# Two 64-row products placed in different row halves, a zero fill on another queue, and more gathers moved ahead in a graph kernel

**Trace summary.** The page is one execution under the profiler, slowest core; times in us unless marked ns, Lnnn a source line. Parts: engine busy times, 40 slices in busy tenths (PEclk is TensorE's granted clock), DMA queues, the critical chain, the costliest instruction groups (busy, mean ns, idle before and its releaser), DMA issues. The chain is left out here.

```text
span 3011.2 us, 60239 instructions
## 1 busy us (share of the span) xinstructions
PE 2548.1 (85%) x13912; PEld 1841.2 (61%) x13912; DVE 1623.8 (54%) x6197; ACT 1131.1 (38%) x2563; POOL 1668.9 (55%) x1779
## 2 busy tenths in 40 slices
PE   1178888888658888869999999999965899999997
PEld 1066666677558888855555555555555677777774
DVE  5466676644756667632222222222265488888886
ACT  0077777740004555532222222222200355555554
POOL 0377777730325421147777777777423466666666
PEclk6578899985559999979999999999965899999998
DMA  9277777753559999974444444444355666666664
GB/s 349 83 199 202 211 208 213 207 164 113 176 160 318 334 321 321 316 215 126 131 129 125 130 131 126 125 126 128 101 154 160 176 198 202 199 200 200 200 201 133
DMA packets 667908, 565.44 MB, mean 188 GB/s; under 512 B 67695, under 2 KB 539097, under 8 KB 667796
## 3 DMA queue, kind: packets, MB, share of 16 engines
q1 hardware_dynamic: 535796, 354.36, 40.2%
q0 software_dynamic: 51648, 115.25, 14.2%
q10 hardware_dynamic: 80352, 94.41, 9.0%
HBM read 359.72 MB, written 204.03 MB: 187 GB/s over the span
## 5 line engine op out<-in xcount | busy, mean ns | idle before, releaser
L1547 POOL DMA_INDIRECT got<-part,idx_h x643 | 610.4, 949 | 214.2 <-issue 185.2
L804 POOL DMA_INDIRECT xx<-in_x,idx_t x392 | 375.8, 959 | 139.6 <-issue 116.4
L1624 DVE TENSOR_TENSOR mb<-psM,b2B 128x512 f32<-128x512 f32 x98 | 67.8, 691 | 623.8 <-PE psM L1582 623.8
L1604 ACT ACTIVATE G<-psH,b1c 128x512 f32<-128x512 f32 x196 | 134.7, 687 | 479.4 <-PE psH L1576 479.4
L832 ACT ACTIVATE hh<-xx,nmr,rstd 128x128 f32<-128x128 f32 x784 | 310.9, 479 | 0.3 <-PE psT L919 0.2
L1377 POOL DMA_INDIRECT dst<-part,idx_h x141 | 133.6, 947 | 308.1 <-ACT ho L1412 205.2
L1779 ACT ACTIVATE z<-v,nmr,rstd 128x128 f32<-128x128 f32 x392 | 161.6, 482 | 282.0 <-DVE nmr L1806 282.0
L1225 PE MATMUL psAf<-ohf,rowsf 128*128 128x128 f32 x704 | 169.3, 418 | 98.7 <-DMA rowsf<-m_rows 47.9
L865 DVE BATCH_NORM_STATS2 stat<-xx 128x6 f32<-128x128 f32 x784 | 160.3, 277 | 160.9 <-issue 115.3
L1713 POOL TENSOR_TENSOR y<-z,gammaB 128x512 f32<-128x512 f32 x98 | 124.7, 1272 | 212.6 <-DVE o L1817 142.1
L1582 PEld LDWEIGHTS psM<-W2s,G 128*128 128x128 f32 x1568 | 182.3, 191 | 73.5 <-issue 73.5
(11 more groups left out here) (275 smaller groups left out, 5275.8 us busy)
## 6 DMA issues: line engine op xcount, KB each, us to landing
pt<-part SPq DMA_DIRECT2D x196, 256.0 KB
part<-ztile SPq DMA_DIRECT2D x7, 3584.0 KB
xx<-in_x SPq DMA_DIRECT2D x98, 256.0 KB
db<-local_rows SPq DMA_DIRECT2D x98, 256.0 KB
h_rows<-hh SPq DMA_DIRECT2D x98, 256.0 KB, 2.9
rows<-h_rows SPq DMA_DIRECT2D x392, 64.0 KB
x<-in_x SPq DMA_DIRECT2D x98, 256.0 KB
x1b<-xo ACTq DMA_DIRECT2D x98, 256.0 KB
```

What stands on the lines that cost most here:

```text
L804: nc.gpsimd.indirect_dma_start(out=xx[g % 8][:, 4 + j, :], out_offset=None, in_=x[:, :], in_offset=bass.IndirectOffsetOnAxis(ap=idx_t[:, g ...
L1547: nc.gpsimd.indirect_dma_start(out=got[g % 4][:, c, j, :], out_offset=None, in_=h1[:, :], in_offset=bass.IndirectOffsetOnAxis(ap=idx_h[:, ...
```

**Starting point.**

| what | value |
|---|---|
| median of 3 runs | 3024.03 us (3023.07 to 3024.85) |
| profiled execution | 3012.97 us, span 3011.2 us |
| PE, DVE, ACT, POOL busy | 85%, 54%, 38%, 55% of the span |
| mean granted TensorE clock | 0.89 |
| 0 to 100 us (start stage and lists) | PE 13.52, DVE 48.33, POOL 3.32 us busy; 274 GB/s |
| 940 to 1280 us (aggregation) | PE 298.18, POOL 114.30 us busy; DMA share 1.06, 325 GB/s |
| 1340 to 2080 us (dense edge pass) | PE 736.81, POOL 547.73 us busy; clock 0.99; DMA share 0.44, 127 GB/s |

**Task.**

```python
h = jnp.maximum(_layernorm(x), 0.0)
x = x + attention_layer(h)                      # first layer
h = jnp.maximum(_layernorm(x), 0.0)
# second layer: NODE_DIM 128, EDGE_DIM 64, HID 256
msg_in = concat([h[src], h[dst], edge_features])            # 128 + 128 + 64
m = gelu(msg_in @ W1 + b1) @ W2 + b2
agg = segment_sum(m, dst) / maximum(cnt, 1)
upd = gelu(concat([h, agg]) @ U1 + b3) @ U2 + b4
x = x + layernorm(upd + h) * gamma + beta
```

**Patch.** The zero fill moves from SyncE's queue to ScalarE's, and its end is waited for at the first far sums instead of at the end of the start stage. The pair list is loaded in the start stage instead of in the list stage. The 64-row part of W1 and the edge features are kept twice, in partitions 0 to 63 and 64 to 127; the four 128-row products of a group come first, then the two 64-row products, one from each half of the partitions. The aggregation gathers 188 receiver tiles instead of 141 (two for each of 94 groups, instead of two and one in turn), and the rings of the dense pass become smaller.

```diff
 # start stage
-                    sp.wait_ge(c_z, 1)
-                    for c in range(0, NB, 56):
-                        sp.dma_start(part1[c:c + 56]..., ztile...).then_inc(c_zero, 16)
-                    sp.dma_start(h1[NPAD:NPAD + P], ztile[:, 0:D]).then_inc(c_zero, 16)
+                    sp.wait_ge(c_edge, 2)
+                    pair_loads(sp, srcdst, c_raw, c_ext)
                     sp.wait_ge(c_list, 1)
...
-                    sp.wait_ge(c_zero, 128)
+                    sp.wait_ge(c_raw, 16)
+                    sp.wait_ge(c_ext, 48)
+                @block.scalar
+                def _(act):
+                    act.wait_ge(c_z, 1)
+                    for c in range(0, NB, 56):
+                        act.dma_start(part1[c:c + 56]..., ztile...).then_inc(zeroed, 16)
+                    act.dma_start(h1[NPAD:NPAD + P], ztile[:, 0:D]).then_inc(zeroed, 16)
 # list stage: the loads stay only for unsorted edges
+                    dve.wait_ge(t_loaded, 1)
+                    for k in (1, 0):
+                        nc.vector.tensor_copy(rawf[:, k, :, :], raw[:, :, :, k]).then_inc(t_flat, 1)
...
-                    dve.wait_ge(t_place, 1)
-                    dve.wait_ge(t_raw, 16)
-                    dve.wait_ge(t_in, 48)
 # far sums of layer one
+                def cleared(eng):
+                    if weighted:
+                        eng.wait_ge(zeroed, 128)
 # aggregation
-                        fetch(dst0[2 * n], 2 * n, 0)
-                        fetch(dst1[n], 2 * n, 1)
-                        fetch(dst0[2 * n + 1], 2 * n + 1, 0)
+                        for g in (2 * n, 2 * n + 1):
+                            fetch(dst0[g], g, 0)
+                            fetch(dst1[g], g, 1)
 # dense edge pass
-                got = 4 buffers; gT, G, mb = 4 buffers each; ef[q] is [DE, 4 * P]
+                got = 3 buffers; gT, G, mb = 2 buffers each; ef[q] is [P, 4 * P]
-                    return 0 if g >= EARLY else 1 + (g % 2 == 0)
+                    return 0 if g >= EARLY else 2
-                                sp.dma_start(ef[q][:, :], edge_t[:, ...])
+                                for c in range(2):
+                                    sp.dma_start(ef[q][c * DE:(c + 1) * DE, :], edge_t[:, ...])
                                 for c in range(2):
                                     hid = slice(c * P, (c + 1) * P)
                                     past(pe, m_gelu, 2 * (g1 - 1) + (c + 1))
                                     nc.tensor.matmul(psH[c][:, :], W1s[:, 0, hid], gT[...][:, 0, :], start=True, stop=False)
                                     nc.tensor.matmul(psH[c][:, :], W1s[:, 1, hid], gT[...][:, 1, :], start=False, stop=False)
-                                    nc.tensor.matmul(psH[c][:, :], W1e[:, hid], ef[g1 % 4][:, :], start=False, stop=True).then_inc(m_hid, 1)
+                                for c in range(2):
+                                    half_rows = slice(c * DE, (c + 1) * DE)
+                                    nc.tensor.matmul(psH[c][:, :], W1e[half_rows, :], ef[g1 % 4][half_rows, :], start=False, stop=True).then_inc(m_hid, 1)
```

More of the change, by code:

```diff
@@ L124, in gnn_kernel @@
         far4 = sb("far4", [NX // 4, 4], I32)
-        pick = sb("pick", [NB // 4, 4, NX])
         rowno = sb("rowno", [P, 1])
@@ L130, in gnn_kernel, with pair_loads @@
         wgt = sb("wgt", [P, S])
+        NQ = NB // 4
+        idx_t = sb("idx_t", [P, NQ, 4, 2], I32)
+        idx_h = sb("idx_h", [P, NQ, 4, 2], I32)
+        inv_t = sb("inv_t", [P, NQ, 4])
+        ready = sb("ready", [1, NQ // 2], I32)
+        zeroed = outer.enter_context(nc.semaphore("zeroed"))
+        ztile = sb("ztile", [P, 4 * P])
+        picks = ExitStack()
+        pick = sb_in(picks)("pick", [NB // 4, 4, NX])
+        listed = ExitStack()
+        sb = sb_in(listed)
+        ext = sb("ext", [P, NB + 2, 2], I32)
+        raw = sb("raw", [NQ, 4, P, 2], I32)
+        place_i = sb("place_i", [P, NB], I32)
+        def pair_loads(eng, pairs, raw_in, ext_in):
+            rows_of = pairs.rearrange("(p c) k -> p c k", c=NB)
+            eng.dma_start(raw[:, :, :, :], pairs.rearrange("(c t p) k -> c t p k", t=4, p=P)).then_inc(raw_in, 16)
+            eng.dma_start(ext[:, 1:NB + 1, :], rows_of).then_inc(ext_in, 16)
+            eng.dma_start(ext[1:P, 0:1, :], rows_of[0:P - 1, NB - 1:NB, :]).then_inc(ext_in, 16)
+            eng.dma_start(ext[0:P - 1, NB + 1:NB + 2, :], rows_of[1:P, 0:1, :]).then_inc(ext_in, 16)
         with ExitStack() as ctx:
@@ L181, in gnn_kernel @@
             ti2 = sb("ti2", [1, 2], I32)
-            ztile = sb("ztile", [P, 4 * P])
             c_in = sem("c_in")
@@ L191, in gnn_kernel @@
             c_main = sem("c_main")
-            c_zero = sem("c_zero")
+            c_edge = sem("c_edge")
+            c_raw = sem("c_raw")
+            c_ext = sem("c_ext")
             c_z = sem("c_z")
@@ L207, in _ @@
                     nc.gpsimd.memset(ztile[:, :], 0.0).then_inc(c_z, 1)
+                    nc.gpsimd.iota(place_i[:, :], [[1, NB]], 0, NB)
                     pool.wait_ge(c_const, 4)
@@ L217, in _ @@
                     sp.dma_start(dstn[:, :], dst[1:NPAD + 1].rearrange("(p c) -> p c", c=NB)).then_inc(c_in, 16)
-                    sp.wait_ge(c_z, 1)
-                    for c in range(0, NB, 56):
-                        sp.dma_start(part1[c:c + 56].rearrange("(g b) x d -> g (b x d)", b=4)
-                                     .rearrange("g (p n) -> p g n", p=P),
-                                     ztile[:, :].rearrange("p (o n) -> p o n", o=1).to_broadcast([P, 14, 4 * P])).then_inc(c_zero, 16)
-                    sp.dma_start(h1[NPAD:NPAD + P], ztile[:, 0:D]).then_inc(c_zero, 16)
+                    sp.wait_ge(c_edge, 2)
+                    pair_loads(sp, srcdst, c_raw, c_ext)
                     sp.wait_ge(c_list, 1)
@@ L236, in _ @@
                     sp.wait_ge(c_lay, 32)
-                    sp.wait_ge(c_zero, 128)
+                    sp.wait_ge(c_raw, 16)
[4 more added lines that the diff above has]
+                    for c in range(0, NB, 56):
+                        act.dma_start(part1[c:c + 56].rearrange("(g b) x d -> g (b x d)", b=4)
+                                     .rearrange("g (p n) -> p g n", p=P),
+                                     ztile[:, :].rearrange("p (o n) -> p o n", o=1).to_broadcast([P, 14, 4 * P])).then_inc(zeroed, 16)
+                    act.dma_start(h1[NPAD:NPAD + P], ztile[:, 0:D]).then_inc(zeroed, 16)
                 @block.tensor
@@ L263, in link @@
                         dve.wait_ge(c_ch, count[0])
+                    nc.vector.memset(ext[:, 0:1, :], -1).then_inc(c_edge, 1)
+                    nc.vector.memset(ext[:, NB + 1:NB + 2, :], -1).then_inc(c_edge, 1)
                     dve.wait_ge(c_const, 5)
@@ L523, in gnn_kernel @@
         end_section()
-        NQ = NB // 4
         inv_d = dram("inv_d", [EPAD, 1])
[L529 to L533, removed]
         with ExitStack() as ctx:
             sb = sb_in(ctx)
-            ext = sb("ext", [P, NB + 2, 2], I32)
-            raw = sb("raw", [NQ, 4, P, 2], I32)
             rawf = sb("rawf", [NQ, 2, 4, P])
@@ L544, in gnn_kernel @@
             h_c = sb("h_c", [P, NQ, 8], I32)
-            place_i = sb("place_i", [P, NB], I32)
             place = sb("place_f", [P, NB])
@@ L564, in gnn_kernel @@
             t_pair = sem("t_pair")
-            t_edge = sem("t_edge")
-            t_place = sem("t_place")
+            t_loaded = sem("t_loaded")
             t_in = sem("t_in")
@@ L588, in _ @@
                 def _(pool):
-                    nc.gpsimd.iota(place_i[:, :], [[1, NB]], 0, NB).then_inc(t_place, 1)
                     pool.wait_ge(t_dst, 16)
@@ L597, in _ @@
                 def _(sp):
[L598 to L608, removed]
+                    with sp.If(unordered(sp) == 1):
+                        pair_loads(sp, srcdst_s, t_raw, t_in)
+                        sp.wait_ge(t_raw, 16)
+                        sp.wait_ge(t_in, 48)
+                        sp.sem_inc(passed, 1)
+                    sp.sem_inc(t_loaded, 1)
                     sp.wait_ge(t_flat, 1)
@@ L652, in link @@
                         dve.wait_ge(t_ch, count[0])
-                    nc.vector.memset(ext[:, 0:1, :], -1).then_inc(t_edge, 1)
-                    nc.vector.memset(ext[:, NB + 1:NB + 2, :], -1).then_inc(t_edge, 1)
+                    dve.wait_ge(t_loaded, 1)
+                    for k in (1, 0):
+                        nc.vector.tensor_copy(rawf[:, k, :, :], raw[:, :, :, k]).then_inc(t_flat, 1)
                     nc.vector.memset(nought[:, :], 0.0)
@@ L661, in _ @@
                     link(nc.vector.tensor_scalar(base7[:, :], base7[:, :], float(NB - 1), float(P), ALU.min, ALU.mult))
-                    dve.wait_ge(t_place, 1)
                     link(nc.vector.tensor_copy(place[:, :], place_i[:, :]))
-                    dve.wait_ge(t_raw, 16)
-                    for k in (1, 0):
```

(84 more changed lines are left out.)

**Estimate beforehand.** The prediction took PE to bind the dense edge pass, with POOL close behind. Likeliest case: 3024 - 53 (dense pass) - 24 (start stage) + 10 (aggregation) = 2957 us; leaning toward fuller overlap, it forecast 2950 us, range 2910 to 2995.

**Outcome.** New time over old: 0.9701, so faster.

The changed kernel takes 2931.4 us (median of 4 runs, 2928.82 to 2933.71) against 3023.55 us before: the ratio is 0.9701, with a 95% interval of 0.9681 to 0.9722. The profiled execution of before was one of its quicker ones (span 3011.2 us), so the two traces differ by 81.9 us (2929.3 us after) where the medians differ by 92; which stage holds the other 10 us isn't shown.

A forecast was written before the change was run, and what follows sets the result against it.

The forecast's parts named there:

- What binds: Dense edge pass before: PE binds with 843 us for 98 groups, POOL close behind with 796 us for 643 gathers.
- full overlap: Dense edge pass: both passes overlap, 1.05 us a group goes, PE and POOL tie near 740 us, about 90 us gained (30%).
- How far the two products overlap: PE in the dense edge pass: the open point, with three cases: one pass overlaps (45%), both (30%), none (20%).
- The case that the prediction took as likeliest: Dense edge pass: issue in order, about 0.5 us a group goes, 50 to 55 us in all, PE binds at about 790 us (45%).
- Without overlap: Dense edge pass: the two 64-row products don't overlap and the pass stays near 840 us (20%).
- The gathers' price: POOL in the dense edge pass: 1.237 us a gather, so 596 gathers take 737 us.
- The start stage: DVE's waits of 28.95 us for lists behind the zero fill and 7.47 us in the list stage: 24 us of 36 gained.
- The aggregation: Aggregation stage: 47 more gathers of 64 KB, 3.1 MB at over 316 GB/s, cost about 10 us.
- The feared way to a slower kernel: Dense edge pass: no overlap, and a gather ring of 3 makes PE wait 49 us, ending at 3059 us; slower 0.05.
- The total: Whole kernel: likeliest case 2957 us, fuller overlap 2920, no overlap 3010; point 2950 us, range 2910 to 2995.

**Why the kernel became 92 us faster, and where the prediction went wrong.**

The main cause is that the dense edge pass had two limits close together, and the change lowered both. Before, TensorE needed 8.60 us for a group of 512 edges, 843 us for 98 groups, and GpSimd's 643 gathers about 796 us. After, TensorE needs 7.38 us a group (the starts of its stretches, without its waits: 0.91 transposes, 2.57 + 0.96 for the 128-row products, 1.05 for the 64-row ones, 1.89 for W2), 723 us, and 596 gathers need 764 us. The pass fell from 871.5 to 792.6 us, which is 79 of the 82 us between the two traces, and GpSimd sets it now. Neither half does this alone. With the two 64-row products taken from the same half of the partitions, so that they can't overlap, the kernel took 2972.53 us, the pass 832.5, and GpSimd waited 73.6 us for TensorE; with the overlap but only 141 tiles gathered ahead it took 2986.34 us, the pass 851.6, and TensorE waited 105.7 us for gathers. The full change took 2931.4 us.

Point by point:

- **What binds.** The prediction took TensorE as the limit with GpSimd close behind, and said that with full overlap both tie near 740 us. The order of the limits before was right. After, they don't tie: GpSimd's 764 us are 41 above TensorE's 723. The pass as a whole is about 28 us longer than the engine that sets it, before (871.5 against 843) as after (792.6 against 764).
- **How far the two products overlap: the step that failed.** The case that the prediction took as likeliest (45%), and built its sum on, was that issue stays in order and only one pass of each product overlaps, about 0.5 us a group. The trace shows all four passes in 1.06 us instead of 2.10. With both products in one half they take 1.91 us, so the overlap saves 0.85 us a group. The Trainium skill (TensorEngine Tiling (Array Packing), Key Properties) says that tiles can run weight loads and matmuls in parallel; the trace agrees, for float32 products of two passes too. The case that held, both passes of each overlapping, is the one that the prediction gave 30%.
- **A term left out.** Without overlap the pass was forecast to stay near 840 us, 98 groups of 8.60. Without overlap, but with the two products moved behind the four 128-row ones, a group measured 8.20 us, 804 us for 98; the prediction gave the new order no term. Before, two spells of 64-row products stood between 128-row ones, and each spell stretched the passes around it: the pair ahead of it took 0.95 us instead of 0.86, its own 1.05 where a pair of 128-row passes takes 0.86, the pair behind it 0.96. That is about 0.38 us a spell, and the new order has one spell a group instead of two. The Trainium skill (TensorEngine Tiling (Array Packing), Key Properties) says that a change of tiling mode drains TensorE; these starts agree with that, at about 0.1 us at each neighbour and 0.2 us in the spell itself.
- **The gathers' price.** 1.237 us was counted for one gather and 737 us for 596. It measured 1.282 us, 764 us. About 8 us of the difference is a slip in the sum: 35 of the 643 gathers before waited for TensorE and show no issue time, but the issue time of the other 608 was spread over all 643; the plain spacing is 1.25 us (0.94 + 0.30). The other 19 us are longer gathers: after the change 73 of 596 took 1.05 us or more, before 9 of 643. So GpSimd stayed 27 us above what the full-overlap case had counted for it.
- **The start stage.** 24 us of 36 were counted; it measured 20.3 us, of which 13.9 are the lists, no longer held back by the zero fill, and the rest the pair list, which is loaded by then. With the zero fill alone put back on SyncE's queue the kernel took 2946.85 us, 15.5 us more, so most of the gain reaches the end.
- **The aggregation.** 10 us more was forecast for 47 more gathers; the two profiles differ by 9.4 us. With 141 gathers in the otherwise changed kernel the stage took 443.6 us, against 445.5 to 449.5 us in the four profiles with 188, so 2 to 6 us are shown to be the gathers' price; the rest of the 9.4 stays open.
- **The feared way to a slower kernel.** A gather ring of three buffers was to make TensorE wait half a microsecond a group. It didn't: GpSimd's 596 gathers never waited for a buffer. TensorE's 47.7 us of waits come close to the 49 us that were feared, but their cause is the pace of the gathers, and 24.6 us of them lie ahead of the first group.
- **The total.** The sum of the likeliest case, 2957 us, was too high by 26 us, and the point of 2950 by 19 us; the time lies in the range, 11 us above the full-overlap sum of 2920. That the range held is in part luck: it was laid over both cases of overlap, and the terms missed in both directions. By the traces the dense pass gave 79 us and not 53, the start stage 20.3 and not 24, and the first edge pass with its far sums lost 7.6 us that no term held.

**What to carry to other kernels.**

Where two engines limit a pipelined stage within a few per cent of each other, price a change on both: relieving one returns only a part until the other is relieved as well (here leaving out the overlap cost 41 us of the 92, and leaving out the 47 gathers 55). Products of 64 rows among 128-row ones cost twice here, by running alone and by each spell's change to and fro: group them, and let two of them read from different halves of the partitions. A bulk fill belongs on a queue on which no short transfer of the critical path waits behind it.

**What was not expected of the hardware.**

Grouping the 64-row products without any overlap took a group from 8.60 to 8.20 us on TensorE. And GpSimd's gathers are not of one length: their mean was 949 and 950 ns in the two kernels in which GpSimd waited for TensorE now and then, and 972 to 978 ns in the four in which it never waited, with gathers of 1.0 to 1.5 us between those of 0.94. With half of the edge features loaded once instead of in every group the mean was still 972 ns. What lengthens them stays open.
